# A four-layer graph network with experts: ScalarE builds the turned one-hot matrix, TensorE multiplies it in BF16 pieces, and the affine norms are folded

**Profile.** How to read it: one execution, slowest core, us unless ns; L and a number is a source line. 1 busy time by engine, 2 the same in 40 slices (tenths; PEclk the granted TensorE clock), 3 DMA queues, 4 the chain that set the end, 5 groups by cost and what they waited for, 6 DMA issues and landing times. The chain is left out here.

```text
span 7089.8 us, 85054 instructions
## 1 busy us (share of the span) xinstructions
PE 5426.1 (77%) x21265; PEld 3965.8 (56%) x21266; DVE 4048.3 (57%) x8410; ACT 2394.9 (34%) x5747; POOL 2934.6 (41%) x2894
## 2 busy tenths in 40 slices
PE   0788759458886678875888488888979998476998
PEld 0566436346664555654666344446768887354776
DVE  5466733356664447764777577762147776794112
ACT  0333212123332133332333255542205554362333
POOL 1566432336660056644666277760007776000000
PEclk9666659766667866766766699998989999796999
DMA  3433323233440044433334111110019999461000
GB/s 89 124 115 116 70 79 110 80 93 114 117 103 12 2 123 114 117 93 98 115 115 100 41 30 32 31 19 18 7 48 345 353 357 254 120 196 16 9 13 23
DMA packets 455428, 710.74 MB, mean 100 GB/s; under 512 B 105113, under 2 KB 334039, under 8 KB 455015
## 3 DMA queue, kind: packets, MB, share of 16 engines
q0 software_dynamic: 142432, 380.88, 19.8%
q1 hardware_dynamic: 310442, 318.36, 14.1%
q10 hardware_dynamic: 2304, 8.52, 0.3%
HBM read 604.94 MB, written 102.97 MB: 100 GB/s over the span
## 5 line engine op out<-in xcount | busy, mean ns | idle before, releaser
L653 POOL DMA_INDIRECT l_edges_stage<-l_h_rows,src_t x832 | 831.9, 1000 | 463.5 <-issue 238.9
L890 PE MATMUL l_edges_ps_sum<-l_edges_msg,l_edges_hot 128*128 128x264 f32 x1664 | 741.2, 609 | 172.2 <-DVE l_attn_acc L764 157.1
L2086 POOL DMA_INDIRECT l_edge_kv<-l_kv_rows,src_t x416 | 465.1, 1118 | 741.0 <-POOLq L1999 557.2
L2522 POOL DMA_INDIRECT l_gate_edges_srow<-l_gate_src_rows,l_gate_edges_idx x512 | 567.6, 1109 | 251.4 <-issue 155.8
L890 PEld LDWEIGHTS l_edges_ps_sum<-l_edges_msg,l_edges_hot 128*128 128x128 f32 x1664 | 446.4, 291 | 373.2 <-DVE l_attn_acc L764 276.9
L2656 PE MATMUL l_gate_edges_ps<-l_gate_edges_wide,l_gate_edges_hot_lo 128*128 128x500 f32 x1024 | 487.0, 633 | 127.3 <-DVE l_gate_edges_wide L2584 127.3
L653 POOL DMA_INDIRECT l2a_edges_stage<-l2a_h_rows,src_t x416 | 414.0, 995 | 236.8 <-issue 114.7
L653 POOL DMA_INDIRECT l2b_edges_stage<-l2b_h_rows,src_t x416 | 413.2, 993 | 237.4 <-issue 116.8
L890 PE MATMUL l2b_edges_ps_sum<-l2b_edges_msg,l2b_edges_hot 128*128 128x272 f32 x832 | 355.3, 581 | 87.6 <-DVE l2b_attn_acc L764 79.8
L890 PE MATMUL l2a_edges_ps_sum<-l2a_edges_msg,l2a_edges_hot 128*128 128x272 f32 x832 | 353.9, 579 | 87.6 <-DVE l2a_attn_acc L764 77.7
L2656 PEld LDWEIGHTS l_gate_edges_ps<-l_gate_edges_wide,l_gate_edges_hot_lo 128*128 128x128 f32 x1024 | 204.9, 205 | 369.6 <-issue 214.5
(11 more groups left out here) (745 smaller groups left out, 11376.6 us busy)
## 6 DMA issues: line engine op xcount, KB each, us to landing
l_val_rows<-l_edge_vj SPq DMA_DIRECT2D x104, 512.0 KB, 5.7
l_agg_stage<-l_val_rows SPq DMA_DIRECT2D x52, 1024.0 KB, 5.3
l_edge_ea<-in_edge_attr SPq DMA_DIRECT2D x388, 128.0 KB, 5.1
l_edges_rel_b<-rel_rows SPq DMA_DIRECT2D x52, 512.0 KB, 4.0
l_experts_w<-in_L_ffn_w SPq DMA_DIRECT2D x32, 512.0 KB, 4.6
l_gate_edges_lo_b<-l_gate_edges_lo_rows SPq DMA_DIRECT2D x64, 256.0 KB, 3.2
l_edges_stage<-l_h_rows,src_t POOLq DMA_INDIRECT x832, 2.8
l2a_edges_rel_b<-rel_rows SPq DMA_DIRECT2D x26, 512.0 KB, 4.0
```

Of the source, the lines that this page charges most:

```text
L653: nc.gpsimd.indirect_dma_start(out=stage[:, c % 2, u, :], out_offset=None, in_=h_rows, in_offset=bass.IndirectOffsetOnAxis(ap=K.src_t[:, c ...
L890: nc.tensor.matmul(ps_sum[u][:], hot[:, g, u, :], msg[:, g % 2, u, :], start=True, stop=True).then_inc(summed, 1)
L2086: nc.gpsimd.indirect_dma_start(out=kv[:, m, u, :], out_offset=None, in_=kv_rows, in_offset=bass.IndirectOffsetOnAxis(ap=K.src_t[:, n * EB ...
L2522: nc.gpsimd.indirect_dma_start(out=srow[:, n % 4, u, :], out_offset=None, in_=src_rows, in_offset=bass.IndirectOffsetOnAxis(ap=idx[:, n * ...
```

**Old kernel.**

| what | before |
|---|---|
| time, median of 3 runs | 7084.44 us (7079.24 to 7089.82) |
| the profiled execution's own time | 7089.82 us |
| its span | 7089.8 us |
| PE busy (TensorE matmul) | 5426.1 us, 77% |
| PEld busy (TensorE weight load) | 3965.8 us, 56% |
| DVE busy (VectorE) | 4048.3 us, 57% |
| ACT busy (ScalarE) | 2394.9 us, 34% |
| POOL busy (GpSimd) | 2934.6 us, 41% |
| DMA over the span | 710.74 MB, mean 100 GB/s |

**Computes.**

```python
h = jnp.einsum('nf,fhd->nhd', x, W)
a_src = jnp.sum(h * att_src, axis=-1)
a_dst = jnp.sum(h * att_dst, axis=-1)
e = jax.nn.leaky_relu(a_src[src] + a_dst[dst], NEG_SLOPE)
e_max = jax.ops.segment_max(e, dst, num_segments=N)
e_exp = jnp.exp(e - e_max[dst])
denom = jax.ops.segment_sum(e_exp, dst, num_segments=N)
alpha = e_exp / (denom[dst] + 1e-16)
out = jax.ops.segment_sum(h[src] * alpha[:, :, None], dst, num_segments=N)
```

**Change tried.** In the four walks:

- `hotT` is BF16 and is built by ScalarE in four parts, each by two activations: Abs(rel - row), then Relu(1 - that).
- The nodes' attention terms are kept as three BF16 pieces whose sum is the float32 value (`adp`); `expand` multiplies all three, 24 columns in a step, and VectorE adds the three products (`tensor_reduce`).
- In layer 2 the self-loop leaves the walk: the walk carries the segment's maximum (`last_max`) and `finish_gat` joins the self-loop to the sums.
- The gathers have three buffers instead of two.
- TensorE gets 14 BF16 matmuls of 512 columns a chunk whose result nobody reads (`keep_warm`).
- `place_f` comes ahead of `turn_maxima`.

Beside the walks: the statistics of the layer norm and the addition of beta are made while the experts (layer 1) or their collection (layer 0) still run, and the norm itself is two operations for each tile of 128 nodes; in the experts of layer 0 GpSimd instead of TensorE waits for the loaded weights.

```diff
-def gat_edges(nc, K, name, h_rows, adn, acc, loops):
-
-
-    AW = 2 * HEADS if loops else HEADS
+def gat_edges(nc, K, name, h_rows, adp, acc, loops):
...
     with Phase(nc, name) as ph:
-        stage = ph.sb("stage", [P, 2, CK, RW])
+        stage = ph.sb("stage", [P, SL, CK, RW])
         rel_b = ph.sb("rel_b", [P, 2, CK * P], BF16)
-        hotT = ph.sb("hotT", [P, CK * P])
+        hotT = ph.sb("hotT", [P, CK * P], BF16)
...
-        ps_ad = ph.psum("ps_ad", [P, CK, AW])
+        ps_ad = ph.psum("ps_ad", [P, CK, PIECES, HEADS])
...
-                        if c >= 2:
-                            pool.wait_ge(msg_built, NG4 * (c - 2) + g + 1)
+                        if c >= SL:
+                            pool.wait_ge(msg_built, NG4 * (c - SL) + g + 1)
                         for u in range(g * GR, (g + 1) * GR):
-                            nc.gpsimd.indirect_dma_start(out=stage[:, c % 2, u, :], out_offset=None, in_=h_rows,
-                                                         in_offset=bass.IndirectOffsetOnAxis(ap=K.src_t[:, c * CK + u:c * CK + u + 1], axis=0)).then_inc(gathered[c % 2], 16)
+                            nc.gpsimd.indirect_dma_start(out=stage[:, c % SL, u, :], out_offset=None, in_=h_rows,
...
-                def nodes_hot(c, j, m):
-                    dve.wait_ge(rel_in[m], j * 16 + 16)
-                    if not (isinstance(c, int) and c == 0):
-                        dve.wait_ge(expanded, c)
-                    nc.vector.tensor_scalar(hotT[:], rel_b[:, m, :], K.row[:], None, ALU.is_equal).then_inc(hotT_built, 1)
-
...
+                def logits(c, j, i):
+                    m = i % 2
                     dve.wait_ge(expanded, c + 1)
-                    dve.wait_ge(gathered[m], j * (16 * CK) + 16 * CK)
-                    nc.vector.tensor_tensor(z[:], stage[:, m, :, HW:RW], ps_ad[:, :, 0:HEADS], ALU.add).then_inc(dv, 1)
-                    if loops:
-                        nc.vector.tensor_tensor(own[:, m], ps_ad[:, :, HEADS:AW], bcast(K.lastb_t[:, bass.ds(c * CK, CK)], HEADS), ALU.add).then_inc(dv, 1)
-                    dve.wait_ge(dv, c * STEP + (2 if loops else 1))
-                    ins = nc.vector.scalar_tensor_tensor(lg[:, m], z[:], 0.2, z[:], ALU.mult, ALU.max)
-                    if loops:
-                        ins.then_inc(dv, 1)
-                        dve.wait_ge(dv, c * STEP + 3)
-                        ins = nc.vector.tensor_tensor(joined[:], lg[:, m], own[:, m], ALU.max)
-                    ins.then_inc(lg_made, 1)
-
...
-                def exponents(c, j, m):
+                def exponents(c, i):
+                    m = i % 2
                     dve.wait_ge(max_turned, c + 1)
                     by_edge = maxT.rearrange("p (k h) -> p k h", h=HEADS)
                     if loops:
-                        nc.vector.tensor_tensor(own_x[:, m], own[:, m], by_edge, ALU.subtract)
+                        nc.vector.tensor_tensor(last_max[:, m], by_edge, bcast(K.last_t[:, bass.ds(c * CK, CK)], HEADS), ALU.mult)
                     nc.vector.tensor_tensor(x[:], lg[:, m], by_edge, ALU.subtract).then_inc(x_made, 1)
...
                     for g, step in enumerate((tile_ends, tile_tops, edge_maxima)):
-                        weigh(c, j, m, g + 1)
+                        weigh(c, i, g + 1)
                         if after >= 1:
-                            step(c + 1, jn, 1 - m, adds(c, g, blks))
+                            step(c + 1, i + 1, adds(c, g, blks))
                         else:
                             for u in range(GR):
                                 adds(c, g, blks)(u)
-                    if after >= 2:
-                        nodes_hot(c + 2, j + 1, m)
                     if after >= 1:
-                        exponents(c + 1, jn, 1 - m)
+                        exponents(c + 1, i + 1)
...
-                def own_weights(c, m, g):
+                def nodes_hot(c, m, loaded, q):
+                    part = hotT[:, q * GR * P:(q + 1) * GR * P]
+                    if q == 0:
+                        act.wait_ge(rel_in[m], loaded)
+                        if not (isinstance(c, int) and c == 0):
+                            act.wait_ge(expanded, c)
+                    nc.scalar.activation(part, rel_b[:, m, q * GR * P:(q + 1) * GR * P], ACT.Abs, bias=nrow[:]).then_inc(hotT_near, 1)
+                    act.wait_ge(hotT_near, c * NG4 + (q + 1))
+                    ins = nc.scalar.activation(part, part, ACT.Relu, bias=K.ones[:, 0:1], scale=-1.0)
+                    if q == NG4 - 1:
+                        ins.then_inc(hotT_built, 1)
+
+                def last_maxima(c, m, g):
                     if loops:
                         act.wait_ge(summed, c * CK + (GR * g + SUM0 - GR))
-                        nc.scalar.activation(msg[:, g % 2, :, HW:MW], own_x[:, m, g * GR:(g + 1) * GR, :], ACT.Exp).then_inc(w_placed, 1)
+                        nc.scalar.copy(msg[:, g % 2, :, HW:MW], last_max[:, m, g * GR:(g + 1) * GR, :]).then_inc(w_placed, 1)
...
-                def chunk(c, m, after):
-                    own_weights(c, m, 0)
+                def chunk(c, m, after, loaded=None):
+                    last_maxima(c, m, 0)
                     for g in range(1, NG4):
                         edges_hot(c, g)
-                        own_weights(c, m, g)
+                        last_maxima(c, m, g)
+                        if after >= 2:
+                            nodes_hot(c + 2, m, loaded, g - 1)
+                    if after >= 2:
+                        nodes_hot(c + 2, m, loaded, NG4 - 1)
                     if after:
                         rescaling(c + 1, 1 - m)
                         edges_hot(c + 1, 0)
                         weights(c + 1)
...
+                act.wait_ge(nrow_made, 1)
+                for c in range(2):
+                    for q in range(NG4):
+                        nodes_hot(c, c, 16, q)
...
+                def keep_warm(n):
+                    for _ in range(n):
+                        nc.tensor.matmul(ps_warm[:], K.warm[:, 0:P], K.warm[:], start=True, stop=True)
+
                 def expand(c, m, blks):
                     pe.wait_ge(hotT_built, c + 1)
                     if not (isinstance(c, int) and c == 0):
                         pe.wait_ge(lg_made, c)
                     for u in range(CK):
-                        last = nc.tensor.matmul(ps_ad[:, u, :], hotT[:, u * P:(u + 1) * P],
-                                                adn[:, bass.ds(blks[u], 1), :].rearrange("p a h -> p (a h)"), start=True, stop=True)
+                        last = nc.tensor.matmul(ps_ad[:, u].rearrange("p j h -> p (j h)"), hotT[:, u * P:(u + 1) * P],
+                                                adp[:, bass.ds(blks[u], 1)].rearrange("p a j h -> p (a j h)"), start=True, stop=True)
                     last.then_inc(expanded, 1)
...
                     scatter(c, 0)
                     if after >= 1:
                         turn_logits(c + 1, 1 - m)
+                    keep_warm(2)
                     scatter(c, 1)
                     if after >= 1:
                         place_ends(c + 1)
+                    keep_warm(2)
                     scatter(c, 2)
                     if after >= 1:
                         place_tops(c + 1)
+                    keep_warm(2)
                     scatter(c, 3)
                     if after >= 2:
                         blks = block_ids(nc, mybir.EngineType.PE, K, c + 2)
+                    keep_warm(2)
                     if after >= 1:
+                        place_f(c + 1)
                         turn_maxima(c + 1)
-                        place_f(c + 1)
                     if after >= 2:
                         expand(c + 2, m, blks)
+                    keep_warm(6)
 
...
-                if adn.shape[2] > HEADS:
-                    own = adn[:, 0:NT, HEADS:2 * HEADS]
-                    ch.link(nc.vector.tensor_tensor(own, h[:, :, HW:RW], h[:, :, RW:RW + HEADS], ALU.add))
-                    nc.vector.scalar_tensor_tensor(own, own, 0.2, own, ALU.mult, ALU.max)
+                near = h[:, :, RW:RW + HEADS]
+                left = near
+                for j in range(PIECES):
+                    piece = adp[:, 0:NT, j, :]
+                    ch.link(nc.vector.tensor_copy(piece, left))
+                    if j + 1 < PIECES:
+                        ch.link(nc.vector.tensor_tensor(rest[:], left, piece, ALU.subtract))
+                        left = rest[:]
+                if own is not None:
+                    ch.link(nc.vector.tensor_tensor(own[:], h[:, :, HW:RW], near, ALU.add))
+                    nc.vector.scalar_tensor_tensor(own[:], own[:], 0.2, own[:], ALU.mult, ALU.max)
 
             @block.tensor
...
                 den = by_head[:, :, :, C]
-                if own_rows is not None:
-                    w = acc[:, 0:NT, HW:HW + HEADS]
-                    ch.link(nc.vector.tensor_tensor(r[:], den, w, ALU.add))
```

(139 more changed lines are left out.)

125 lines of the change are left out of this document (75 added, 50 removed).

**Predicted.** The prediction took GpSimd's gathers, 20.3 us a chunk, to bind next and a chunk to take 21.0 us. It summed 7084 - 307 (walks) - 40 (norms) = 6737 us, within 6620 to 6900.

**Outcome.** Change in run time: -5.0%.

The changed kernel takes 6735.91 us (median of 4 runs, 6726.70 to 6744.72) where the kernel before takes 7087.13 us beside it: a ratio of 0.9503, 95% interval 0.9489 to 0.9517. The profiled execution took 6744.72 us, and its trace spans 6742.9 us.

The account below looks back on a forecast made before the run.

Parts of the forecast that it names:

- the terms of the sum: Whole kernel: 7084 us before, less 307 us in the walks and 40 us in the norms, gives 6737 us.
- VectorE loses the comparison: Walks: 1.28 us a chunk leaves VectorE, the reduction gives back perhaps 0.5; its own 17.1 us in 2a becomes about 16.
- Expand falls from 4.8 us below 2: TensorE in the walks: expand, 4.8 us a chunk, falls below 2 in BF16, and VectorE no longer waits for it.
- If the clock is held: TensorE's sums: with idle matmuls holding the clock near full, 14.3 us a chunk comes near 10, and VectorE's waits shrink.
- What binds next is GpSimd: Walks: a gather costs 0.995 us and 0.28 of issue, so 16 a chunk take 20.3 us and set the limit.
- the 21.0 that was taken: Walks: forecast chunk length in us, 3.1 us shorter in layer 2 and 2.8 in layers 0 and 1.
- The third buffer takes GpSimd's waits away: Gathers in the walks: a third buffer removes GpSimd's waits; no separate size was given.
- The walks save 307 us: Four walks: 3.1 us a chunk in layer 2 and 2.8 in layers 0 and 1, times 52 each.
- the norms 40: Affine norm, about 40 us a layer: half goes, saving 40 us in both layers together.
- the rest cancels: All other effects of the change on the kernel's time were taken to cancel, adding nothing to the sum.
- the 20 a layer that were given to it: Affine norm: half of about 40 us a layer goes, 40 us in both.
- The other side: Walks: clock stays low despite idle matmuls of about 6 us; TensorE sets about 25 us a chunk, 7150 us; slower 0.09.

**Why the prediction came true, and the step of it that failed.**

The forecast was 6737 us and the time is 6735.91 us. That closeness is in part luck: the terms of the sum were off by 21 us each way.

The main cause of the gain is a pair: 14 idle BF16 matmuls in each of the 26 chunks of a walk over the edges, which keep TensorE's granted clock at 0.92 to 0.95 in the walks instead of 0.64 to 0.69, and a BF16 expand (the product of the one-hot matrix `hotT` with the nodes' terms) of 1.4 us instead of 4.6 to 5.0, which makes the room in which the idle matmuls run. With the idle matmuls left out of the changed kernel it takes 7004 us and the clock is 0.64 to 0.72; with expand put back to float32 it takes 6990 us at a clock of about 0.86; the kernel before with the idle matmuls added takes 7027 us at about 0.86. In the four walks, which the whole change shortens by 286 us, these three save 23, 30 and 53 us. So both of the pair are needed. No run had the pair without the rest of the change, and the third gather buffer is worth 56 us beside it, so that the pair is enough is not shown. With the float32 expand, TensorE goes from expand through the idle matmuls to the next sums without a pause; what the higher clock saves on the sums is lost ahead of them, and VectorE waits about 3 us a chunk for the turned (transposed) logits.

The trace shows what a low clock costs. At a turn of VectorE's loop in 2a, the first attention of layer 2, TensorE stood idle for 4.71 us behind its idle matmuls, waiting for VectorE. The four sums behind that took 3.99 us, those of the next group 2.55 us:

```profile
2485.59 1.46 PE L875 MATMUL l2a_edges_ps_warm<-warm 128*128 128x512 bf16 x6
2491.76 3.99 PE L915 MATMUL l2a_edges_ps_sum<-l2a_edges_msg,l2a_edges_hot 128*128 128x272 f32 x8 [4.71 <-DVE l2a_edges_msg L751]
...
2496.92 2.55 PE L915 MATMUL l2a_edges_ps_sum<-l2a_edges_msg,l2a_edges_hot 128*128 128x272 f32 x8
```

The granted clock was 1.00 up to the end of the idle matmuls and 0.50, the lower of its two levels (1.2 of 2.4 GHz), in the slow sums (us, busy us of each engine, then the clock, DMA share and GB/s):

```profile
2484.30:2487.00 2.70, 2.70 (x23) 1.50 (x22) 1.75 (x6) 1.73 (x6) 2.09 (x3) 1.00 0.37 103
...
2491.70:2495.50 3.80, 3.74 (x8) 2.75 (x9) 2.74 (x5) 0.00 (x0) 2.84 (x3) 0.50 0.42 112
```

Not every fall stands behind a pause: at the next such turn the clock was 0.61 already in the idle matmuls, six of which took 2.27 us there and 1.46 here. And the pause of 1.81 us in an ordinary chunk did no harm: the sums behind it took 2.10 us.

The Trainium skill says in "TensorE: Matmul & The Clock Gate", Part 1: "the default state is throttled, and activity releases the throttle." The runs here agree: leaving out matmuls whose result nobody reads made the sums slower, on average 0.57 us a row instead of 0.45 in 2a.

Point by point:

- *VectorE loses the comparison, 1.28 us a chunk, and comes to about 16 us of its own.* The count is right (15.9 us in 2a), its worth is nil. The time went into the wait for the turned maxima just behind it, 13.7 us in that walk before and 63.8 after. With the comparison put back on VectorE, at 0.75 us with a BF16 result, the kernel took 6738 us. The wait ends when TensorE is through with the fourth group of sums, two of the idle matmuls, `place_f` and the turning itself, whoever builds the matrix. By the same run the move to ScalarE, which the change is named after, brought nothing.
- *Expand falls from 4.8 us below 2, and VectorE waits for it no longer.* Right: 16 matmuls in 1.41 us, and the wait of 31.6 us in 2a is gone. That this was also what lets the idle matmuls run for nothing was not seen.
- *If the clock is held, the sums fall from 14.3 us a chunk to near 10.* Right: in layers 0 and 1 they took 541.5 us over 52 chunks, 10.4 us each.
- *What binds next is GpSimd, whose 16 gathers take 20.3 us.* This step failed. The gathers do take about 20 us, but nothing waits for them: VectorE waited for a gather once in the walk of 2a, in the first chunk, and GpSimd began its last gather 22 us before VectorE read the rows of that chunk (2848.8 and 2871.4 us). What sets the pace is the turns between VectorE and TensorE: of 21.4 us a chunk in 2a VectorE is busy 15.9 and idle 5.5, of which 2.6 go to the wait for the turned maxima. That all four walks come to 21.3 us on average, near the 21.0 that was taken, is chance: most chunks take 19.8 to 20.7 us, a few about 22, those with a turn of VectorE's loop, every sixth, about 25, and the first of a walk about 30.
- *The third buffer takes GpSimd's waits away.* Right (84.6 us in 2a before, 6.4 after); with two buffers the changed kernel takes 6792 us, so it is worth 56 us.
- *The walks save 307 us, the norms 40, the rest cancels.* The walks saved 286 us. (In layers 0 and 1 the chunk before was taken as 23.8 us, from the gathers in a stretch wider than the walk; by the exponents it was 24.0 to 24.1.) Outside them it was 61. The norm behind layer 0 is now two operations of 0.48 us on each of 25 tiles, and the 22 us between layer 1 and 2a fit the 20 a layer that were given to it. The rest did not cancel. Of the 32 us between the walks of layers 0 and 1, 18 came without the new norm, in the kernel before with the idle matmuls and with the experts' weights awaited by GpSimd; that it is the latter was not tested alone. The stretch between 2a and 2b is 10 us shorter, which no run took apart.
- *The other side was a clock that stays low although the idle matmuls run.* It didn't come: 0.94 in 2a, and about 0.86 even with the float32 expand.

**What to carry to other kernels.**

Where TensorE is the partner of short turns with another engine, its clock is a cost of every turn. Matmuls that nobody reads paid here in full only where they ended before the next real work was ready, so look for the stretch that they would fill before adding them. Taking an operation off a busy engine saves little if a wait stands right behind it that grows by as much: see first what ends that wait. And an engine whose rate comes near the pace of a loop is not the limit unless somebody waits for it; its lead over its reader tells.

**What was not expected.**

The turn of VectorE's loop, now every six chunks instead of every two, costs about 5 us: a chunk with the turn takes 24.6 to 26.2 us where its neighbours take 20 to 22, three times in a walk. VectorE's wait there is put down to issue, three waits of about 3 us a walk (9.1 us in 2a; before, at the same operation, 11 waits of at most 0.2 us). At such turns in 2a TensorE, idle meanwhile, ran the next sums at a low clock. With expand back in float32 the waits were still there (8.2 us in 2a), but the chunks with a turn took 23.9 to 24.4 us there, where their neighbours took 23.7 to 24.0: most of the wait fell beside TensorE's longer work. The queue that carries instructions moved more, too; before, then after:

```profile
q14 instruction: 136, 1.11, 0.1%
```

```profile
q14 instruction: 236, 1.93, 0.1%
```

The Trainium skill ("Runtime: NRT & Kernel Launch", Instruction fetch mechanics) says that a taken branch to code outside the fetched window has to wait for a DMA. The traces are in line with that, but no run changed the loop's length alone, so the cause stays open.

A comparison of 128x2048 BF16 values took 1.28 us on VectorE with a float32 result and 0.75 us with a BF16 result.
